# Node stages of a four-layer graph network: one residual operation per tile, epsilon on ScalarE, a chunk's last tile on VectorE

**Profiler page.** One profiled execution on the slowest core, in us unless ns is written; L12 is line 12 of the kernel. 1 busy time (PEld: TensorE's weight loads), 2 busy tenths in 40 slices (PEclk: granted clock), 3 DMA queues, 4 the chain that ended last, 5 costly groups with the idle time before them and its releaser, 6 DMA issues. The chain is left out here.

```text
span 4905.3 us, 72936 instructions
## 1 busy us (share of the span) xinstructions
PE 3837.4 (78%) x14102; PEld 1906.9 (39%) x14102; DVE 3538.7 (72%) x8505; ACT 2331.3 (48%) x6704; POOL 3500.2 (71%) x3640
## 2 busy tenths in 40 slices
PE   1999996776699999999920288888897888877666
PEld 0333334554244444444310133333674333335554
DVE  1666667999488888888868554544896555549999
ACT  0233323555455555555446543433896333335555
POOL 1666667999578877887634466666697666659998
PEclk9999997877799999999955598998998999988777
DMA  9222225665455555545469622222995222237665
GB/s 392 67 67 67 69 67 176 213 214 189 106 125 129 130 126 129 123 124 124 108 227 368 222 67 65 67 65 58 323 355 187 67 68 67 68 86 211 192 189 160
DMA packets 585571, 718.23 MB, mean 146 GB/s; under 512 B 79012, under 2 KB 409194, under 8 KB 585224
## 3 DMA queue, kind: packets, MB, share of 16 engines
q1 hardware_dynamic: 492812, 536.17, 36.1%
q0 software_dynamic: 86400, 142.71, 11.2%
q10 hardware_dynamic: 6268, 38.40, 1.9%
HBM read 488.77 MB, written 245.93 MB: 150 GB/s over the span
## 5 line engine op out<-in xcount | busy, mean ns | idle before, releaser
L539 POOL DMA_INDIRECT aggregates<-agg_out,scatter_index x600 | 615.8, 1026 | 400.9 <-issue 258.0
L1285 ACT ACTIVATE y_chunk<-residual,ln_minus_mean_rstd,ln_rstd 128x160 f32<-128x160 f32 x1568 | 691.7, 525 | 372.9 <-POOL ln_minus_mean_rstd L1348 287.9
L1344 POOL TENSOR_TENSOR ln_rstd<-ln_var_eps,minus_half 128x4 f32<-128x4 f32 x392 | 485.1, 1238 | 143.3 <-DVE ln_var_eps L1433 84.4
L1251 PE MATMUL psum<-self_weights,x_chunk_T 128*128 128x160 f32 (+1 forms) x2352 | 493.0, 362 | 64.7 <-DVE node_mid L1376 31.0
L522 POOL DMA_INDIRECT gathered<-x_layer,gather_index x400 | 395.5, 989 | 177.2 <-issue 118.6
L1251 PEld LDWEIGHTS psum<-self_weights,x_chunk_T 128*128 128x128 f32 x2352 | 414.1, 224 | 110.4 <-issue 63.2
L615 PE MATMUL psum<-identity,scaled_x 128*128 128x128 f32 x600 | 145.8, 282 | 373.6 <-DVE scaled_x L689 312.4
L1441 DVE BATCH_NORM_STATS2 ln_stats<-residual 128x6 f32<-128x160 f32 x1568 | 389.2, 307 | 0.1
L561 ACT ACTIVATE scaled_x<-gathered,sh_times_attr 128x160 f32<-128x160 f32 x400 | 138.4, 417 | 459.7 <-DVE sh_times_attr L672 307.0
L1329 POOL TENSOR_TENSOR agg_chunk<-agg_chunk,x_chunk 128x640 f32<-128x640 f32 x196 | 327.5, 1671 | 15.4
L638 PE MATMUL psum<-hidden,weights 64*128 64x512 f32 x300 | 185.8, 702 | 193.4 <-ACT hidden L573 131.4
(11 more groups left out here) (222 smaller groups left out, 10592.5 us busy)
## 6 DMA issues: line engine op xcount, KB each, us to landing
x_layer<-y_chunk SPq DMA_DIRECT2D x294, 320.0 KB, 5.3
x_chunk<-x_layer SPq DMA_DIRECT2D x294, 320.0 KB, 4.7
agg_chunk<-aggregates SPq DMA_DIRECT2D x196, 320.0 KB, 5.5
sh_rows<-in_sh_big SPq DMA_DIRECT2D x50, 768.0 KB
agg_chunk<-aggregates SPq DMA_DIRECT2D x98, 384.0 KB, 6.0
aggregates<-zero_rows ACTq DMA_DIRECT2D x1, 36864.0 KB
x_chunk<-in_x SPq DMA_DIRECT2D x98, 322.0 KB, 3.0
agg_chunk<-aggregates SPq DMA_DIRECT2D x98, 322.0 KB, 3.7
```

What stands on the lines that cost most here:

```text
L539: eng.indirect_dma_start(agg_table[:, :], bass.IndirectOffsetOnAxis(idx_last[:, q, b:b + 1], 0), agg_out[:, q, b, :], None, bounds_check=N ...
L1251: eng.matmul(o[:, b, 0:ns + 96], x_t[:, k4, (2 * half + b) * 128:(2 * half + b) * 128 + 128], self_w[:, k, 0:ns + 96], start=b == 0, stop= ...
L1285: op = eng.activation(y_out[:, buf, b, :], res[:, buf, b, :], ACT.Identity, bias=shift[:, buf, b:b + 1], scale=rstd[:, buf, b:b + 1])
L1344: eng.tensor_tensor(rstd[:, buf, :], var_eps[:, q, :], minus_half[:, 0:T], ALU.pow)\
```

**Timings so far.**

| what | value |
|---|---|
| median of 3 runs | 4850.13 us |
| profiled execution: time, span | 4907.07 us, 4905.3 us |
| busy share of the span: PE, DVE, ACT, POOL | 78%, 72%, 48%, 71% |
| layer 0 node stage, 770 to 1020 us: busy PE, DVE, ACT, POOL; DMA share | 189.73, 239.64, 134.43, 231.68 us; 0.70 |
| layer 1 node stage, 2470 to 2720 us: the same | 9.50, 193.26, 141.53, 107.20 us; 0.97 |
| layer 3 node stage, 4460 to 4880 us: the same | 290.84, 420.00, 226.23, 382.48 us; 0.63 |
| L1409 in layer 3, 128x4 | mean 933 ns |
| L1376 in layers 0 and 3, 128x640 from PSUM | mean 801 and 810 ns |

**Reference program.**

```python
x = _layernorm(x + L0(x, node_vec1, ...))   # sc(x)*attr, plus alpha*conv with attr twice
x = _layernorm(x + L1(x, ...))              # attention over edges; adds x once more inside
x = _layernorm(x + L2(x, ...))              # gated features: silu, out_v * gates
x = _layernorm(x + L3(x, node_vec1, ...))   # cos(angle)*sc(x)*attr + sin(angle)*conv*attr

def _layernorm(x, axis=-1, eps=1e-05):
    m = jnp.mean(x, axis=axis, keepdims=True)
    v = jnp.var(x, axis=axis, keepdims=True)
    return (x - m) / jnp.sqrt(v + eps)
```

**Change tried.** In layers 0 and 3 the scaled product is no longer written to SBUF and added there in a second pass; one operation per tile multiplies the product in PSUM by the node's factor and adds the prepared aggregates. GpSimd prepares three of the four tiles of a chunk, and VectorE the fourth. The addition of epsilon to the variance and the negation of the mean move from VectorE to ScalarE in all four layers. In layer 3, two operations with immediate constants become operations with constants held as tensors.

```diff
+TP = 3
...
+        eps_col = sb("epsilon_column", [128, 1])
+        quarter = sb("quarter_turn", [128, 2, T])
+        magic = sb("rounding_constant", [128, 2, T])
...
 node_tensor:
-                    wait(eng, S["mid"] if l == 2 else S["u_scaled"], c - 1)
+                    wait(eng, S["mid"] if l == 2 else S["res"], c - 1)
...
 node_scalar, after the normalisation is applied:
+                lag = SUM[l] + 1
+                if live(s, lag, NC):
+                    c, buf, q = s - lag, (par - lag) % RB, (par - lag) % 2
+                    eng.wait_ge(S["aggr"], at(S["aggr"], c + 1))
+                    wait(eng, S["rstd"], c - 1)
+                    wait(eng, S["shift"], c - 1)
+                    eng.activation(var_eps[:, q, :].unsqueeze(2), mv[:, buf, :, 1:2], ACT.Identity, bias=eps_col[:, 0:1])\
+                       .then_inc(S["eps"], 1)
+                    eng.activation(neg_mean[:, q, :].unsqueeze(2), mv[:, buf, :, 0:1], ACT.Copy, scale=-1.0)\
+                       .then_inc(S["neg_mean"], 1)
...
 node_gpsimd:
-                    rows = agg_in[:, buf, :, 0:D]
-                    eng.tensor_tensor(rows, rows, by.unsqueeze(2).to_broadcast([128, T, D]), ALU.mult)\
+                    rows = agg_in[:, buf, 0:TP, 0:D]
+                    eng.tensor_tensor(rows, rows, by[:, 0:TP].unsqueeze(2).to_broadcast([128, TP, D]), ALU.mult)\
...
-                    eng.tensor_tensor(rows, rows, x_in[:, buf, :, 0:D], ALU.add).then_inc(S["agg_x"], 1)
+                    eng.tensor_tensor(rows, rows, x_in[:, buf, 0:TP, 0:D], ALU.add).then_inc(S["agg_x"], 1)
...
 node_vector, scaled_u:
-                eng.tensor_tensor(mid[:, q, :, 0:D], u[:, :, 0:D], by.unsqueeze(2).to_broadcast([128, T, D]), ALU.mult)\
-                   .then_inc(S["u_scaled"], 1)
+                wait(eng, S[f"load{buf}"], loaded(l, c, buf))
+                for b in range(TP, T):
+                    by = turned[:, q, 1, b:b + 1] if l == 3 else attr_2[:, bass.ds(c * T + b, 1)]
+                    op = eng.scalar_tensor_tensor(out=agg_in[:, buf, b, 0:D], in0=agg_in[:, buf, b, 0:D], scalar=by,
+                                                  in1=x_in[:, buf, b, 0:D], op0=ALU.mult, op1=ALU.add)
+                op.then_inc(S["agg_x_last"], 1)
+                eng.wait_ge(S["agg_x"], at(S["agg_x"], c + 1))
+                for b in range(T):
+                    if b == TP:
+                        eng.wait_ge(S["agg_x_last"], at(S["agg_x_last"], c + 1))
+                    by = turned[:, q, 0, b:b + 1] if l == 3 else attr_all[:, bass.ds(c * T + b, 1)]
+                    op = eng.scalar_tensor_tensor(out=res[:, r, b, :], in0=u[:, b, 0:D], scalar=by,
+                                                  in1=agg_in[:, buf, b, 0:D], op0=ALU.mult, op1=ALU.add)
+                op.then_inc(S["res"], 1)
...
 node_vector, residual and step:
-                eng.tensor_tensor(res[:, r], mid[:, q, :, 0:D], agg_in[:, buf, :, 0:D], ALU.add).then_inc(S["res"], 1)
...
-                    eng.tensor_tensor(turn[:, aq, 1, :].unsqueeze(2), agg_in[:, abuf, :, D:D + 1],
+                    eng.tensor_tensor(turn_1[:, aq, :].unsqueeze(2), agg_in[:, abuf, :, D:D + 1],
...
-                    eng.tensor_scalar(turn[:, aq, 0, :], turn[:, aq, 1, :], 0.25, None, ALU.add).then_inc(S["turn"], 1)
+                    eng.tensor_tensor(turn[:, aq], turn_1[:, aq, :].unsqueeze(1).to_broadcast([128, 2, T]), quarter[:, :, :],
+                                      ALU.add).then_inc(S["turn"], 1)
...
-                    eng.tensor_scalar(turn_k[:, aq], turn[:, aq], MAGIC, MAGIC, ALU.add, ALU.subtract)\
-                       .then_inc(S["turn"], 1)
+                    eng.scalar_tensor_tensor(out=turn_k[:, aq], in0=turn[:, aq], scalar=MAGIC, in1=magic[:, :, :],
+                                             op0=ALU.add, op1=ALU.subtract).then_inc(S["turn"], 1)
...
-                    eng.tensor_scalar(var_eps[:, q, :].unsqueeze(2), mv[:, buf, :, 1:2], EPS, None, ALU.add)\
-                       .then_inc(S["eps"], 1)
-                    eng.tensor_scalar(neg_mean[:, q, :].unsqueeze(2), mv[:, buf, :, 0:1], -1.0, None, ALU.mult)\
-                       .then_inc(S["neg_mean"], 1)
```

More of the change, by code:

```diff
@@ L235, in gnn_kernel @@
             turn = sb("angle_turns", [128, 2, 2, T], scope=part)
+            turn_1 = sb("angle_in_turns", [128, 2, T], scope=part)
             turn_k = sb("angle_whole_turns", [128, 2, 2, T], scope=part)
@@ L256, in gnn_kernel @@
                                 "yq0 yq1 ys0 ys1 z")
-        node_sems = sems("node", "act aggr agg_scaled agg_x applied eps feat gated half load0 load1 load2 load3 load4 load5 load6 load7 mid "
+        node_sems = sems("node", "act aggr agg_scaled agg_x agg_x_last applied eps feat gated half load0 load1 load2 load3 load4 load5 load6 load7 mid "
                                  "neg_mean res rstd shift stats store0 store1 store2 store3 tail transposed trig turn u_mm "
-                                 "u_scaled xt_copied")
+                                 "xt_copied")
         NODE = {l: node_sems for l in range(4)}
@@ L287, in node_counts @@
             if l not in (0, 3):
-                n.update(agg_scaled=0, agg_x=0, u_scaled=0)
+                n.update(agg_scaled=0, agg_x=0, agg_x_last=0)
             n.update(turn=4 * NC, trig=NC, half=NC) if l == 3 else n.update(turn=0, trig=0, half=0)
@@ L318, in apart @@
         def apart(eng):
-            eng.wait_ge(P["consts"], 3)
+            eng.wait_ge(P["consts"], 7)
         def apart_from(eng, value):
@@ L391, in setup_gpsimd @@
             eng.memset(ones_col[:, :], 1.0).then_inc(P["consts"], 1)
+            eng.memset(eps_col[:, :], EPS).then_inc(P["consts"], 1)
+            eng.memset(quarter[:, 0, :], 0.25).then_inc(P["consts"], 1)
+            eng.memset(quarter[:, 1, :], 0.0).then_inc(P["consts"], 1)
+            eng.memset(magic[:, :, :], MAGIC).then_inc(P["consts"], 1)
             eng.memset(ident[:, :], 0.0).then_inc(P["ident0"], 1)
@@ L1263, in node_scalar @@
             S = NODE[l]
+            if l == 0:
+                eng.wait_ge(P["consts"], 7)
             def step(s, par):
@@ L1310, in step @@
                     held(eng, loaded(l, c, buf), S[f"load{buf}"])
-                    held(eng, c - 1, S["u_scaled"])
+                    held(eng, c - 1, S["res"])
                     held(eng, c * T)
@@ L1316, in step @@
                         eng.wait_ge(S["trig"], at(S["trig"], c + 1))
-                        wait(eng, S["u_scaled"], c - 1)
+                        wait(eng, S["res"], c - 1)
                         eng.tensor_tensor(turned[:, q], trig[:, q],
@@ L1360, in node_vector, with scaled_u @@
             S = NODE[l]
-            def scaled_u(c, buf, q):
+            def scaled_u(c, buf, q, r):
                 u = psum[:, 4 + 2 * q:6 + 2 * q, :].rearrange("p a (b c) -> p (a b) c", c=256)
@@ L1370, in scaled_u @@
                     return
+                wait(eng, S["applied"], c - 3)
                 if l == 3:
                     eng.wait_ge(S["half"], at(S["half"], c + 1))
-                    by = turned[:, q, 0, :]
-                else:
-                    by = attr_all[:, bass.ds(c * T, T)]
-                eng.tensor_tensor(mid[:, q, :, 0:D], u[:, :, 0:D], by.unsqueeze(2).to_broadcast([128, T, D]), ALU.mult)\
-                   .then_inc(S["u_scaled"], 1)
+                wait(eng, S[f"load{buf}"], loaded(l, c, buf))
[12 more added lines that the diff above has]
+                op.then_inc(S["res"], 1)
             def residual(c, buf, r, q):
@@ L1392, in residual @@
                     return
-                eng.wait_ge(S["u_scaled"], at(S["u_scaled"], c + 1))
-                eng.wait_ge(S["agg_x"], at(S["agg_x"], c + 1))
-                eng.tensor_tensor(res[:, r], mid[:, q, :, 0:D], agg_in[:, buf, :, 0:D], ALU.add).then_inc(S["res"], 1)
             def step(s, par):
@@ L1402, in step @@
                     wait(eng, S["trig"], a - 1)
-                    eng.tensor_tensor(turn[:, aq, 1, :].unsqueeze(2), agg_in[:, abuf, :, D:D + 1],
+                    eng.tensor_tensor(turn_1[:, aq, :].unsqueeze(2), agg_in[:, abuf, :, D:D + 1],
                                       attr_2[:, bass.ds(a * T, T)].unsqueeze(2), ALU.mult).then_inc(S["turn"], 1)
                 if l != 1 and live(s, U[l], NC):
-                    scaled_u(s - U[l], (par - U[l]) % NB, (par - U[l]) % 2)
+                    scaled_u(s - U[l], (par - U[l]) % NB, (par - U[l]) % 2, (par - U[l]) % RB)
                 if angles:
                     eng.wait_ge(S["turn"], at(S["turn"], 4 * a + 1))
-                    eng.tensor_scalar(turn[:, aq, 0, :], turn[:, aq, 1, :], 0.25, None, ALU.add).then_inc(S["turn"], 1)
+                    eng.tensor_tensor(turn[:, aq], turn_1[:, aq, :].unsqueeze(1).to_broadcast([128, 2, T]), quarter[:, :, :],
+                                      ALU.add).then_inc(S["turn"], 1)
                 lag = SUM[l] + 1
@@ L1420, in step @@
```

(8 more changed lines are left out.)

**Estimate beforehand.** The prediction took VectorE and GpSimd holding each other up to bound layer 0, busy VectorE layer 3 and ScalarE layer 2. Its terms: 4850 - 95 - 70 + 30 = 4715 us, range 4645 to 4795.

**Outcome.** New time over old: 0.9728, so faster.

The changed kernel takes 4730.45 us (median of 4 runs, 4727.18 to 4743.81) against 4854.05 us for the kernel before in the same comparison: ratio 0.9728, interval 0.9685 to 0.9771. It is faster by 123.6 us.

The account below looks back on a forecast made before the run.

Parts of the forecast that it names:

- Layer 0: 95 us gained: Layer 0 node stage: shorter GpSimd operations and unheld PSUM residuals cut a chunk from 4.75 to about 3.8 us.
- Layer 3: 70 us gained: Layer 3 node stage: less VectorE work and relieved GpSimd cut a chunk from 5.12 to 4.4 us, gaining 70 us.
- Layer 2: 30 us lost: Layer 2 node stage: busy ScalarE gets two more operations a chunk, 0.15 to 0.2 us each, losing about 30 us.
- The route to a slower end: VectorE two-SBUF operations still wait: layers 0 and 3 unchanged, layer 2 pays 0.4 us a chunk, 4890 us; slower: chance 0.06.

**Why the forecast came out, and where it was off.**

The forecast was 4715 us; the median is 4730.45 us, and the direction and most of the sum held. Judged term by term:

**Layer 0: 95 us gained, forecast; 94.4 us in the traces.** The forecast read the stage as two engines that hold each other up and gave a chunk 0.95 us less, from shorter GpSimd operations and from residual operations that read PSUM and pass freely. Both shares are shown, each by a kernel that has it alone. With only the product left in PSUM, the stage went from 441.2 to 394.1 us, VectorE's residual addition from 1350 to 790 ns and GpSimd's addition from 1833 to 1426 ns. With only the split of the tiles (three prepared by GpSimd, the fourth by VectorE) it went to 399.2 us. Together, 346.8 us. The forecast also named the epsilon addition that left VectorE; that brought nothing here: with it and the negation of the mean back on VectorE the layer took 340.9 us, 5.9 less. The close fit is in part luck: 4.75 us was the length of one chunk where the stage's mean was 4.55, and the 3.8 us expected came out as 3.58, so two errors of 0.2 us cancelled. The rule behind the first share is in the Trainium skill, "SBUF — State Buffer", section "Who interferes with whom": a VectorE instruction with two SBUF inputs contends with a GpSimd instruction that reads SBUF, and one with at most one SBUF input, outside the modes that use both ports, does not. By that rule, moving one operand to PSUM is enough, and the trace agrees: 790 instead of 1350 ns for the same 640 elements a row.

**GpSimd sets the pace, not VectorE.** That was the main cause of the gain, in layers 0 and 3: its stream has hardly a gap, and the change made it shorter. In the stretches read here GpSimd waited for other engines for 0.6 of 390 us in layer 0 and 2.0 of 440 in layer 3 before the change, and for 0 of 300 and 0.4 of 340 after it. With all four tiles given back to GpSimd, the kernel took 4838.48 us, only about 22 us under the 4860.02 us of the kernel before in that comparison, although VectorE had less work; VectorE stood idle for 132.2 of 330 us in layer 0, waiting for GpSimd. With only the split of the tiles, the kernel took 4764.11 us against 4853.92, a gain of 90 us, although VectorE had one operation more a chunk; the whole change gained 124 us, after losing about 25 in layer 2. VectorE's 100% before the change was partly waiting: an operation that is held counts as busy in this profile, as the epsilon addition of four elements a row shows, with 1310 ns on average in layer 0 and 156 in layer 3.

**Layer 3: 70 us gained, forecast; 103.9 us in the traces.** This is the term that was mis-sized. The forecast set 4.4 us a chunk, because it took VectorE, busy throughout, as the limit there and expected the two angle operations to stay held; the stage came to 3.90 us. One of them stayed held, at 882 ns for eight elements a row, and the other fell from 933 to 229 ns. But the held operation did not set the pace: with all four tiles on GpSimd it lasted 1298 ns and the stage 433.8 us, with the split of the tiles alone 132 ns and the stage 389.5 us. GpSimd's stream set it here too, and what had been stretched in it was the power, not mainly the addition as in layer 0: the power takes 1017 ns where it took 1581, and the addition had taken 1502 where it takes 1426 unstretched. VectorE is close behind: with epsilon and the negated mean back on it, the stage took 13.2 us more. That the form of the angle constants has no part in it is shown by the kernel with immediate constants: 380.2 us for the stage against 377.9.

**Layer 2: 30 us lost, forecast; 25.6 us in the traces.** ScalarE was full there, busy 288.80 of 290 us after the change, and got two operations a chunk. With both back on VectorE the stage returned from 308.8 to 283.6 us. The forecast charged 0.15 to 0.2 us for each; a chunk grew by 0.26 us for the two. The Trainium skill, "ScalarE: Activation LUTs", section "What ACT_TABLE_LOAD costs", gives about 280 ns plus 0.833 ns an element a row for one with a bias from SBUF, and says that operations back to back overlap by about 93 ns; the epsilon operation lasted 284 ns in layer 0, in agreement. In layer 2 itself the profile has 448 ns for it and 355 for the negation, with operations that overlap: the groups of ScalarE add up to 454 us in the 290 us.

**The sum.** The terms gave 135 us; the traces 163.3; the medians 123.6. The forecast took a saving that was read from an execution of 4907 us away from a median of 4850 us. Against the traces, layer 3 was put too small and the base lay some 50 us off the rows, and the two errors worked against each other: that the sum came within 16 us is in part luck. Both traces of the kernel before have a layer 3 stage of 482 us, and no execution of 4855 us was traced, so how much of the 103.9 us the median execution gains is not known. By estimate it is some 45 to 60 us, if the shorter time of such an execution lies in layer 3, as the time outside the node stages (3437 to 3451 us in seven of eight traces) and the faster start of that layer (4.4 us a chunk, then 5.0) suggest. Then the 70 us of the forecast were somewhat too much for the median, not too little.

**The route to a slower end** was that operations on two SBUF tensors go on waiting for a whole GpSimd operation. They do, in part, but little of it is left: VectorE's operation on the last tile took 523 ns on average in layer 0 where it takes 380 in layer 3, and the power took 1114 ns in layer 0, against 1019 with that operation left out.

**What to carry to other kernels.**

Where two engines hold each other up, look for the one whose stream has no gaps and shorten that stream; the other's 100% may be waiting that is booked as work. Moving a single operand into PSUM can free both engines without one operation less. Work moved to a third engine has to be priced in every stage that shares the code: here layer 2 paid 25 us for the 13 us that layer 3 gained.

**What the runs showed of the hardware that was not expected.**

A GpSimd operation does not always hold VectorE for all of its time. Timeline of the kernel before, early in layer 3 and, in the last two lines, later:

```profile
4456.78 1.01 POOL L1344 TENSOR_TENSOR ln_rstd<-ln_var_eps,minus_half 128x4 f32<-128x4 f32 x1
...
4457.10 0.81 DVE L1395 TENSOR_TENSOR residual<-node_mid,agg_chunk 128x640 f32<-128x640 f32 x1
...
4703.04 0.81 DVE L1395 TENSOR_TENSOR residual<-node_mid,agg_chunk 128x640 f32<-128x640 f32 x1
4703.06 1.67 POOL L1344 TENSOR_TENSOR ln_rstd<-ln_var_eps,minus_half 128x4 f32<-128x4 f32 x1
```

The residual on two SBUF tensors started 0.32 us into the power and ended 0.12 us after it; neither was stretched. Later in the stage the power started 0.02 us after the residual and took 1.67 us. So in these rows the order of the two starts decides whether the power takes 0.66 us more. The Trainium skill, "SBUF — State Buffer", section "SBUF: two separate sides", says that whichever starts first, a VectorE operation with two SBUF inputs or a GpSimd operation, keeps the shared ports for the whole instruction. Here the measurement decides: for a power of four elements a row the hold was over after 0.32 us at most.

TensorE's granted clock, a mean over its two levels of 1.2 and 2.4 GHz, was 0.79 in layer 0 and 0.78 in layer 3 before, and 1.00 and 0.99 after, for the same products. The windows of the kernel before:

```profile
790.00:1180.00 390.00, 298.73 (x1444) 213.67 (x1443) 390.00 (x1031) 215.41 (x509) 366.24 (x340) 0.79 0.69 214
...
4440.00:4880.00 440.00, 306.38 (x1489) 226.99 (x1487) 440.00 (x1403) 238.78 (x610) 401.30 (x437) 0.78 0.63 192
```

TensorE was busy for 77% and 70% of these stretches before, and for 78% and 65% of them after, so its busy time shrank with the stage. GpSimd, which set the pace, shows no wait for TensorE in these stretches. With only the product left in PSUM, layer 3 was 50.6 us shorter than in the trace of the kernel before at a granted clock of 0.79 (4400 to 4740 us), so the higher clock is not what made that part; for the rest no run separates the two.
